# State layer's lead: token halves through to the step's product, the gate sum on GpSimd inside the scan, and three of seven diagonals on ScalarE

## The diff under test

- The inner channels' input products of the first token half become pieces of their own (`m_in`), and the taps, tanh, silu and inner product (`m_dbl` 0 and 1) are made by token half. The step's product is issued by halves too, its tanh stays at full width. The result of the inner product goes to a tile of its own.
- The second z product, the columns of C and their copies move to the start of the scan; warm-up matmuls of the lead are dropped.
- The silu of z, one VectorE operation in the lead before, becomes a product and a sum on GpSimd, each 128x1024, after drive 26.
- The diagonals of the first three turned states are made by ScalarE, four activations of 128x128 each, in two parts; GpSimd makes the other four, after drives 10, 14, 18 and 22. The diagonal of D is made much earlier, in job 0.
- The first transposition of the layer (`m_norm` 0) stands one step later, behind the last product of job 0.

```diff
--- before.py
+++ after.py
@@ -115,8 +115,10 @@
         NSC, NDC, NBR = 8, 2, 8
         TURNED = (1, 3, 5, 7, 9, 11, 13)
         PLAIN = tuple(n for n in range(NS) if n not in TURNED)
-        EARLY_DIAGS = 1
-        DIAG_AFTER = {4: 1, 7: 2, 10: 3, 13: 4, 16: 5, 19: 6}
+        ACT_DIAGS = 3
+        DIAG_AT = {4 * k + 3 + part: (k, part) for k in range(ACT_DIAGS) for part in range(2)}
+        DIAG_AFTER = {10: 3, 14: 4, 18: 5, 22: 6}
+        Z_SILU_AFTER = 26
         ROWS_BY_DMA = ((2, 3), (3, 4), (4, 6), (6, 8), (8, 10), (10, 12), (12, 14), (14, 16))
         TOP_PARTS = 6
         QUANT_PARTS = 12
@@ -161,8 +163,8 @@
             + [(END + (0, 1, 1, 2, 3, 4, 5, 6)[c], "att_turn", c) for c in range(8)]
             + [(END + (2, 4, 6, 8)[c], "omix", c) for c in range(J)]
             + [(END + (4, 6, 8, 9)[j], "out_rows", j) for j in range(J)],
-            "mamba": [(-5, "m_norm", 0), (6, "m_norm", 1)] + [((7, 8, 9, 12)[c], "m_xz", c) for c in range(2 * HALVES)]
-            + [(14, "m_dbl", 0), (16, "m_cols", 0)] + [(17 + 2 * c, "m_dt", c) for c in range(HALVES)] + [(25, "m_out", 0), (27, "m_out", 1)],
+            "mamba": [(-4, "m_norm", 0), (6, "m_norm", 1)] + [(-3 + c, "m_in", c) for c in range(HALVES)] + [((7, 8, 9, 22)[c], "m_xz", c) for c in range(2 * HALVES)]
+            + [((10, 14)[c], "m_dbl", c) for c in range(2)] + [(21, "m_cols", 0)] + [(17 + 2 * c, "m_dt", c) for c in range(HALVES)] + [(25, "m_out", 0), (27, "m_out", 1)],
         }
         IN_STEP = {"vmix": 0, "vturn": 1, "den_turn": 1.5, "att": 2, "mix_turn": 3.2, "pq": 3.4, "pk": 3.5, "att_turn": 4, "omix": 5, "out_rows": 6}
         AT = {(what, c): u for pieces in PIECES.values() for u, what, c in pieces}
@@ -170,7 +172,7 @@
                        key=lambda piece: (piece[0], IN_STEP.get(piece[1], 3), piece[1:]))

         AFTER_UNITS = ("att_turn", "omix", "out_rows")
-        BY_DVE = {"pq", "pk", "m_dbl", "m_cols", "den_rows", "att_turn", "out_rows", "f_lin", "f_att", "m_out"}
+        BY_DVE = {"pq", "pk", "m_dbl", "den_rows", "att_turn", "out_rows", "f_lin", "f_att", "m_out"}

...
@@ -186,10 +188,13 @@
         LEAD_BANK |= {("pq", p): TB for p in range(2)} | {("pk", p): TB + 1 for p in range(2)}
         LEAD_BANK |= {(what, c): (EB, EB + 1, SB + 2, SB + 1)[c] for what in ("value", "value_turn") for c in range(4)}
         LEAD_BANK |= {("vmix", c): EB + c % 2 for c in range(NMIX)}
-        MAMBA_BANK = {("m_norm", 0): 2, ("m_norm", 1): 3, ("m_dbl", 0): 1, ("m_cols", 0): 0, ("m_dt", 0): EB, ("m_dt", 1): EB + 1,
+        MAMBA_BANK = {("m_norm", 0): 2, ("m_norm", 1): 3, ("m_dbl", 0): 1, ("m_dbl", 1): 2, ("m_cols", 0): 0, ("m_dt", 0): EB, ("m_dt", 1): EB + 1,
                       ("m_out", 0): EB, ("m_out", 1): EB + 1}
-        MAMBA_BANK |= {("m_xz", c): (EB, EB + 1, TB, TB + 1)[c] for c in range(2 * HALVES)}
+        MAMBA_BANK |= {("m_in", c): EB + c for c in range(HALVES)}
+        MAMBA_BANK |= {("m_xz", c): (0, TB + 1, TB, TB + 1)[c] for c in range(2 * HALVES)}
         HELD = {("pq", 0): 3, ("pk", 0): 2, ("pq", 1): 1, ("pk", 1): 1}
+        ACT_HELD = {("m_in", 1): 9, ("m_xz", 2): 11, ("m_cols", 0): 1}
+        IN_SCAN = {("m_cols", 0), ("m_xz", 3)}
         last_in, act_takes, dve_takes = {}, {}, {}
         for k, (g, what, c, n) in enumerate(order):
...
@@ -339,7 +344,8 @@
         w_taps = region_b[:, 6 * S:7 * S].rearrange("p (k c) -> p k c", k=CONV)
         mb["C_diag"] = region_a[:, :].rearrange("p (n j c) -> p n j c", j=J, c=P)
         mb["stateT"] = split(region_b[:, 2 * S:4 * S], 2)
-        mb["dt_low"] = mb["nT"][0:RANK, :]
+        mb["dbl"] = region_b[:, 7 * S:]
+        mb["dt_low"] = mb["dbl"][0:RANK, :]
         mb["D_diag"] = split(region_b[:, 5 * S + P // 2:5 * S + P // 2 + HALVES * P], HALVES)
...
@@ -618,24 +627,20 @@
                             for h in range(2):
                                 if u == M_NORM_AT[h][1]:
                                     layer_norm_power(pool, "m_ln", mb, n, h)
-                            if u == CONV_AT:
-
-                                wait_taken(pool, "m_xz", 0, 0)
-                                pool.wait_ge(sem("w_halved"), 2)
-                                pool.tensor_tensor(mb["D_diag"],
-                                                   ident[:, :].rearrange("p (h c) -> p h c", h=1).broadcast_to([P, HALVES, P]),
-                                                   D_sb[:, :].rearrange("p (h c) -> p h c", c=1).broadcast_to([P, HALVES, P]),
-                                                   ALU.mult).then_inc(sem("D_diag"), 1)
                             if u == SCAN_AT:
-                                wait_taken(pool, "m_cols", 0, 0)
-                                for k in range(EARLY_DIAGS):
-                                    state_diagonal(k)
                                 pool.wait_ge(sem("dtx"), HALVES)
                                 for v in range(UN):
                                     if v not in DVE_DRIVES:
                                         drive(pool, v, sem("drive_pool"))
                                     if v in DIAG_AFTER:
+                                        wait_taken(pool, "m_cols", 0, 0)
                                         state_diagonal(DIAG_AFTER[v])
+                                    if v == Z_SILU_AFTER:
+                                        wait_taken(pool, "m_xz", 2, 0)
+                                        wait_taken(pool, "m_xz", 3, 0)
+                                        pool.tensor_tensor(mb["y"], mb["y"], mb["zs"], ALU.mult).then_inc(sem("z_times_tanh"), 1)
+                                        pool.wait_ge(sem("z_times_tanh"), 1)
+                                        pool.tensor_tensor(mb["zs"], mb["zs"], mb["y"], ALU.add).then_inc(sem("z_silu"), 1)
...
                                 pool.tensor_tensor(w_taps.rearrange("p k c -> p c k"), w_rows,
                                                    w_in[:, P:2 * P].rearrange("p (c k) -> p c k", k=1).broadcast_to([P, P, CONV]),
                                                    ALU.mult).then_inc(sem("taps"), 1)
+                                pool.wait_ge(sem("w_halved"), 2)
+                                pool.tensor_tensor(mb["D_diag"],
+                                                   ident[:, :].rearrange("p (h c) -> p h c", h=1).broadcast_to([P, HALVES, P]),
+                                                   D_sb[:, :].rearrange("p (h c) -> p h c", c=1).broadcast_to([P, HALVES, P]),
+                                                   ALU.mult).then_inc(sem("D_diag"), 1)
...
+                def inner_product(bank, a):
+
+                    pe.wait_ge(sem("w_halved"), 2)
+                    for h in range(HALVES):
+                        pe.wait_ge(sem("conv_silu"), HALVES * a + h + 1)
+                        ins = pe.matmul(bank[:, tokens_of(a)], w_x[:, h, :], mb["conv"][:, h, tokens_of(a)],
+                                        start=(h == 0), stop=(h == HALVES - 1))
+                    return ins
+
+                def step_product(bank, c, a):
+
+                    pe.wait_ge(sem("dt_low"), a + 1)
+                    return pe.matmul(bank[:, tokens_of(a)], w_dt[:, c * P:(c + 1) * P], mb["dt_low"][:, tokens_of(a)],
+                                     start=True, stop=True)
...
@@ -826,20 +850,22 @@
                                             stop=(e == E // 2 - 1))
                     elif what == "m_xz":
                         wait_taken(pe, "m_norm", 1, n)
-                        ins = input_product(bank, c, HALF_S)
+                        if c == 3:
+                            input_product(bank, c, tokens_of(0))
+                        ins = input_product(bank, c, slice(HALF_S - CONV + 1 if c == 0 else HALF_S, S))
+                    elif what == "m_in":
+                        wait_taken(pe, "m_norm", 0, n)
+                        pe.wait_ge(sem("params"), 16 * 10)
+                        ins = input_product(bank, c, tokens_of(0))
                     elif what == "m_dbl":
-                        pe.wait_ge(sem("w_halved"), 2)
-                        for h in (1, 0):
-                            pe.wait_ge(sem("conv_silu"), HALVES - h)
-                            ins = pe.matmul(bank, w_x[:, h, :], mb["conv"][:, h, :], start=(h == 1), stop=(h == 0))
+                        ins = inner_product(bank, c)
                     elif what == "m_cols":
                         for j in range(J):
                             for h in range(HALVES):
                                 ins = pe.matmul(bank[:, j * NS:(j + 1) * NS], mb["conv"][:, h, j * P:(j + 1) * P],
                                                 w_x[:, h, RANK + NS:XD], start=(h == 0), stop=(h == HALVES - 1))
                     elif what == "m_dt":
-                        pe.wait_ge(sem("dt_low"), 1)
-                        ins = pe.matmul(bank, w_dt[:, c * P:(c + 1) * P], mb["dt_low"], start=True, stop=True)
```

(190 more changed lines are left out.)

38 lines of the change are left out of this document (15 added, 23 removed).

## The computation

```python
x = x + 0.5 * L0_ffn(layernorm(x))       # x: 8 x 512 x 128
x = x + L0_attn(layernorm(x))
x = x + 0.5 * L0_ffn(layernorm(x))
x = x + 0.5 * L1_ffn(layernorm(x))       # attention with chosen experts ("job" 0)
x = x + L1_attn(layernorm(x))            # the state layer ("mamba")
x = x + 0.5 * L1_ffn(layernorm(x))       # "job" 1

def L1_attn(x):                          # 256 inner channels, 16 states, 4 taps, rank 64
    x_branch, z_branch = split(x @ W_in, 2)
    x_conv = silu(causal_depthwise_conv(x_branch, conv_w) + conv_b)
    x_dbl = x_conv @ W_x
    dt_low, Bm, Cm = x_dbl[:, :64], x_dbl[:, 64:80], x_dbl[:, 80:]
    dt = max(sigmoid(dt_low @ W_dt + b_dt) * 0.099 + 0.001, 1e-4)
    A = -exp(A_log)
    # over the tokens t
    h = exp(dt[t, :, None] * A) * h + (dt[t] * x_conv[t])[:, None] * Bm[t]
    y[t] = sum(h * Cm[t], axis=-1)
    y = (y + x_conv * D_param) * silu(z_branch)
    return y @ W_out
```

## The kernel as it stood

| | before |
|---|---|
| time, median of 3 | 399.18 us |
| profiled execution: its own time, span of the slowest core | 400.82 us, 399.1 us |
| spans of the 8 cores | 394.0 to 399.1 us |
| granted clock of TensorE, by core | 0.979 to 0.996 |
| busy: PE, DVE, ACT, POOL | 360.9, 296.5, 254.5, 95.0 us |
| 200 to 210 us: PE, DVE, ACT, POOL busy | 6.16, 6.77, 5.55, 3.87 of 10 us |
| 210 to 256 us (scan): PE, DVE, ACT, POOL busy | 42.47, 44.64, 26.56, 41.36 of 46 us |
| granted clock, 187 to 262 us | 1.00 |

### Profiler output for the unedited kernel

How to read it: one execution, slowest core, us unless ns; L and a number is a source line. 1 busy time by engine, 2 the same in 40 slices (tenths; PEclk the granted TensorE clock), 3 DMA queues, 4 the chain that set the end, 5 groups by cost and what they waited for, 6 DMA issues and landing times.

```text
span 399.1 us, 9613 instructions; the slowest of 8 cores (394.0 to 399.1 us)
## 1 busy us (share of the span) xinstructions
PE 360.9 (90%) x3728; PEld 251.4 (63%) x3728; DVE 296.5 (74%) x512; ACT 254.5 (64%) x575; POOL 95.0 (24%) x112
## 2 busy tenths in 40 slices
PE   2697887999999999999968999887899999999997
PEld 0367555666676766688634656455566767776687
DVE  4964969876899876544569999879876899877542
ACT  1144327888889998811455655227888889998711
POOL 3120220000000392000139999110000000491000
PEclk9998999899999999999999999999999999999999
DMA  5700000300000000000044110000300000000000
GB/s 130 167 15 2 0 2 3 54 1 2 2 2 2 2 2 2 0 3 2 2 96 168 58 53 0 2 2 1 54 2 2 2 2 2 2 2 2 0 3 28
DMA packets 18668, 8.73 MB, mean 22 GB/s; under 512 B 11632, under 2 KB 17328, under 8 KB 18624
## 3 DMA queue, kind: packets, MB, share of 16 engines
q1 hardware_dynamic: 16624, 7.40, 7.4%
q10 hardware_dynamic: 2000, 0.72, 0.8%
HBM read 7.30 MB, written 0.82 MB: 20 GB/s over the span
## 4 chain that ended last, share of the span: by engine, by line
PE 68%; DVE 13%; issue 7%; POOL 5%; ACT 4%; DMA 3%; SPq 0%; DVEq 0%; ACTq 0%; POOLq 0%
PE ps L708 15%; PE ps L677 14%; PE ps L695 7%; PE ps L722 5%; PE ps L660 5%; PE ps L819 4%; PE ps L792 4%; POOL arena L481 4%; PE ps L825 2%; DVE arena L1367 2%; PE ps L718 2%; DMA region_c<-rows_d 1%; PE ps L870 1%; PE ps L888 1%; DMA x_main<-in_L_attn_x_dram 1%
## 5 line engine op out<-in xcount | busy, mean ns | idle before, releaser
L1191 DVE TENSOR_REDUCE nmax<-ps 128x2 f32<-128x1024 f32 x64 | 78.3, 1224 | 29.5 <-PE ps L677 29.1
L1006 ACT ACTIVATE prob<-ps,nmax 128x512 f32<-128x512 f32 x128 | 87.5, 693 | 3.0 <-DVE nmax L1191 2.7
L560 POOL TENSOR_TENSOR arena<-chosen_o,token_of 128x512 f32<-128x512 f32 x32 | 32.9, 1071 | 163.0 <-DVE chosen_o L1282 163.0
L677 PE MATMUL ps<-qk 64*128 64x512 f32 x384 | 62.0, 427 | 2.2 <-ACT prob L1006 1.2
L708 PE MATMUL ps<-probT,v_sb 128*64 128x256 f32 x512 | 62.3, 385 | 0.0
L269 DVE COPY probT<-ps 128x512 f32<-128x512 f32 x64 | 43.6, 682 | 6.9 <-PE ps L695 6.9
L695 PEld LDWEIGHTS ps<-ident,prob 64*128 64x128 f32 x1024 | 41.5, 138 | 11.2 <-issue 3.1
L677 PEld LDWEIGHTS ps<-qk 64*128 64x128 f32 x384 | 31.1, 184 | 27.3 <-issue 12.5
L1143 ACT ACTIVATE probT<-ps 128x512 f32<-128x512 f32 x64 | 38.5, 602 | 13.7 <-PE ps L695 13.6
L708 PEld LDWEIGHTS ps<-probT,v_sb 128*64 128x64 f32 x512 | 34.3, 136 | 15.9 <-issue 0.3
L695 PE MATMUL ps<-ident,prob 64*128 64x64 f32 x1024 | 42.5, 222 | 0.7 <-issue 0.7
(11 more groups left out here) (213 smaller groups left out, 569.0 us busy)
## 6 DMA issues: line engine op xcount, KB each, us to landing
region_c<-rows_d SPq DMA_DIRECT2D x6, 512.0 KB, 5.2
region_c<-in_L_ffn_Wq_dram SPq DMA_DIRECT2D x1, 512.0 KB, 13.2
region_c<-in_L_ffn_Wk_dram SPq DMA_DIRECT2D x1, 512.0 KB, 14.3
gates_d<-gate_o SPq DMA_DIRECT2D x2, 256.0 KB, 2.3
chosen_o<-gates_d SPq DMA_DIRECT2D x2, 256.0 KB, 4.2
region_c<-rows_d SPq DMA_DIRECT2D x2, 256.0 KB, 5.5
x_main<-in_L_attn_x_dram SPq DMA_DIRECT2D x2, 128.0 KB, 3.5
region_c<-in_L_ffn_Wv_dram ACTq DMA_DIRECT2D x1, 256.0 KB, 7.3
```

The source lines that it names most:

```text
L560: pool.tensor_tensor(diag_o[:, b * GB:(b + 1) * GB, o], per_token.rearrange("p g (t e) -> p g t e", t=1).broadcast_to([P, GB, TM, E]), tok ...
L677: ins = pe.matmul(ps[:, SB + 2 * w % 4 + o, :], qk[o * DH:(o + 1) * DH, p % 2, 0, l, j * P:(j + 1) * P], qk[o * DH:(o + 1) * DH, p % 2, 1, ...
L1006: act.activation(prob[:, v % NB, :], ps[:, SB + v % 4, :], ACT.Exp, bias=nmax[:, p, j, o:o + 1], accum_out=den[:, p, j, o:o + 1]).then_inc ...
L1191: dve.tensor_reduce(nmax[:, p, j, :], ps[:, SB + 2 * w % 4:SB + 2 * w % 4 + 2, :], X, ALU.max, negate=True).then_inc(sem("row_max"), 1)
```

## Timing with the edit

New time over old: 0.9952, so close to no change.

| | before | changed |
|---|---|---|
| time, median | 399.36 us (20 runs) | 397.95 us (20 runs) |
| ratio to before, 95% interval | 1 | 0.9952 (0.9940 to 0.9964) |
| profiled execution, span of the slowest core | 399.1 us (core 3) | 396.3 us (core 7) |
| statistics of half 1 to those of half 2 | 5.00 us | 4.00 us |
| statistics of half 2 to the first scan | 17.49 us | 14.55 us |

The account below looks back on a forecast made before the run. The prediction took the second token half to bound the lead and GpSimd's queue to hold drive 27 until 245.0 us. Gains of 4.4 us (lead) and 1.5 (scan), less some 2.4, made 3.4: 395.8 us, range 393.8 to 398.0.

Parts of the forecast that it names:

- The lead: State layer before the first scan: halved operations start the tanh about 4.5 us earlier and the first drive 4.4 us earlier.
- width term: In the lead's taps and silus: 256-element operations were estimated at 0.4 to 0.45 us each.
- the forecast's end of the taps: In the lead, the taps were to end near 195.3 us, ahead of the inner product near 197.5 us.
- TensorE's warm matmuls as a burden in the lead: In the lead before the change, 2.74 us of warm matmuls stood in TensorE's queue ahead of the step's first tanh.
- Diagonals off GpSimd: In the scan, GpSimd's diagonals at 1.1 us each held VectorE back by about 1.5 us; four stay on GpSimd.
- the ScalarE work fits between the decays: In the scan, ScalarE's diagonals fall into steps without turned states and fit; no separate size given.
- The gate sum on GpSimd: Ahead of drive 27: two 128x1024 operations at 2.3 us each, 4.6 us, giving back some 2.4 us.
- from the last scan to the end nothing was to change: Scans from 27 to the end keep their 5.65 us, the last starting near 250.5 us instead of 253.9.
- The strongest way to a slower time: TensorE's clock falls to half in the lead and ScalarE's work delays decays, about 402 us; slower overall had chance 0.06.
- The second part of that way: In the scan, ScalarE's extra work late in each step delays the two-buffer decays, some 0.3 us in 24 steps.

## Review

### Why the prediction held, and where its steps missed

The forecast was 395.8 us, a gain of 3.4 us, most likely within 1%. The measured 397.95 us lies within its range, 393.8 to 398.0, but at the very top, and the sum was 1.5 us too hopeful on a gain of 1.9 us. **Main cause of the outcome:** the scan starts 3.9 us earlier and would run 1.9 us shorter, and the gate's two operations on GpSimd take 3.9 of these 5.9 us back: 3.1 in the scan, by a stall in front of scan 27, and 0.8 behind it, through TensorE's clock. With the gate's two GpSimd operations merely put behind the last drive the kernel took 394.29 us, a ratio of 0.9863 to before instead of 0.9952.

1. *The lead, forecast at 4.4 us.* Right in its mechanism, 0.5 us too large. The scan starts 22.49 us after the first half's statistics before and 18.55 us after the change: 3.94 us. The forecast's width term was too low: a 256-wide tap took 0.51 us, not 0.40 to 0.45, which is 0.2 to 0.3 us over three taps. The rest lay ahead of the taps: they start 1.77 us after the second half's copy, where the forecast's end of the taps leaves about 1.5.
2. *TensorE's warm matmuls as a burden in the lead.* The forecast named these 2.74 us among what stood in TensorE's queue ahead of the tanh. They were no burden. Taking them alone out of the kernel before made it 2.6 us slower (402.37 us, ratio 1.0066): TensorE then idled 2.22 us, the granted clock fell from 1.00 to 0.50 on five of the eight cores, and there products of the lead ran at 1.2 GHz. Where the clock held, dropping them was worth 0.11 us. In the changed kernel the first half's products stand in that place: TensorE is busy all of 195 to 198 us at a clock of 1.00 on its slowest core, and the way from the second half's statistics to the first scan takes 14.54 to 14.56 us on all eight cores. No run put the warm matmuls back into the changed kernel.
3. *Diagonals off GpSimd, forecast at 1.5 us in the scan.* Right, and 0.4 us low. First to last scan was 46.93 us before, and with the gate sum at the end it measured 44.99 us: 1.94 less. With all seven diagonals back on GpSimd as well it was 47.81 us, of which about 1 us comes from a first diagonal that stood in the way of the drives only there. That the ScalarE work fits between the decays was right: the longest stall of VectorE but the one ahead of scan 27 is 0.23 us on the slowest core.
4. *The gate sum on GpSimd, forecast at 4.6 us of its time and 2.4 us given back.* Right in place (scan 27) and in price: two operations of 2.39 and 2.35 us, 4.8 us with the gap between them. What it gave back was 0.7 us too low: a stall of 2.83 us, and 3.08 us of the scan in all (48.07 us, against 44.99 with the two operations behind the last drive). Part of this is a slip in the forecast's sum: by its own terms VectorE would have reached scan 27 at 242.3 us (248.24 us, where it started before, less 4.4 and 1.5) and not near 243, so that with drive 27 ending at 245.0 us the sum would have given back 2.7 us and come to a gain of 3.2 us. The same work on VectorE was one operation of 1.23 us before. The Trainium skill ("GPSIMD Engine Reference", section 4.1, Engine selection) has GpSimd about half as fast as VectorE for elementwise operations of two inputs; this trace agrees, 2.39 us against 1.23 for the same 128x1024.
5. *The step that failed: from the last scan to the end nothing was to change.* It got 0.8 us longer: 4.68 us from last scan to gating instead of 3.87 (0.5 to 0.9 us longer on seven cores, no longer on one). The stall that was forecast on VectorE also stops TensorE, which waits for the same state (idle 2.42 us). Its clock then fell to 0.50, and the sums were not done when VectorE was. With three matmuls on TensorE in that gap, and VectorE's stall left as it was (2.93 us), the clock stayed at 1.00 and the distance was 3.86 us again. The Trainium skill says in "TensorE: Matmul & The Clock Gate", Part 1, that "the default state is throttled, and activity releases the throttle"; the trace agrees here, with a full clock while TensorE was fed and half clock after it had idled 2.42 us.
6. *The strongest way to a slower time was a clock that falls in the lead.* The clock did fall, to 0.50 between about 202 and 206 us on the slowest core, but only around the first scan (202.03 us), where VectorE doesn't wait for the scan's first products (3.56 us instead of 1.95). TensorE is recorded as busy in all of 195 to 202 us there, so what lowered the clock at this place is open. On one other core, 1, where the clock was 0.50 from 202 to 208 us, a decay came late and VectorE lost 1.09 us, but about half of that came out of the later stall (2.36 us instead of 2.8 to 3.1). The main loss came at the other end of the scan. The second part of that way, decays held back by some 0.3 us in 24 steps, didn't happen.

The pieces add up: 1.00 and 2.94 us gained before the first scan, 1.14 lost in the scan (1.94 gained, 3.08 given back), 0.81 lost behind it, 1.99 us in all, against 1.9 us measured. Beside the forecast's terms (4.4 and 1.5 gained, 2.4 given back) that is 0.5 us less, 0.4 more, 0.7 more given back, and 0.8 that wasn't in it. The first two misses cancel, which is luck, and the range held the rest by 0.05 us.

Not shown by a run: how much of the lead's 3.94 us each of the halved operations brings. Shown is that leaving the warm matmuls out of the kernel before brings none of it (at best 0.11 us), and that the new place of the first transposition brings 0.17 us at most: with that transposition a step earlier again, the statistics of the second half came 1.0 us later and the scan still only 0.17 us, since in the changed kernel VectorE had a tap, waiting for ScalarE, in its queue ahead of the normalisation.

### What to carry to other kernels

When work is moved to an engine that feeds the critical one, ask not only whether its total fits but where its queue has slack: the same 4.8 us cost a stall of 2.83 us before the fifth drive from the end and nothing behind the last, because its result was needed only at the end. A wait on one engine can cost more than its own length when TensorE waits on it too: read the granted clock in the stretch behind each idle time of TensorE. Before dropping matmuls that "only warm", check that something else fills their place; here they carried 2.6 us in the kernel before, while the changed kernel's lead kept a clock of 1.00 up to 198 us without them on seven cores (0.97 on the eighth).

### What the runs showed of the hardware that was not expected

- The fall of the clock differs by core for one and the same schedule. Without the warm matmuls the statistics of the second half to the first scan took 17.38 us on three cores (clock 1.00 throughout), 19.0 on three (0.50 for about 3 us, then 1.00 again) and 20.7 on two (0.50 to the end of the lead), with the same idle time of 2.22 us ahead of the inner product on all eight. The whole kernel follows the slowest core.
- A fall of TensorE's clock that costs little in one kernel can cost more in the next: with the gate sum at the end, first to last scan took 44.80 to 45.98 us by core. On core 0 the clock was 0.50 from 200 to 204 us and 0.67 from 204 to 208, the first turned state (pair 2) came late, ScalarE stood 1.92 us for it in front of a decay, and VectorE lost 1.11 us. In the changed kernel the later stall hides about half of such a loss: on core 1 it was 1.09 us, and first to last scan took 48.62 us, against 48.07 to 48.15 on the others.
- A VectorE tap of half the width took two thirds of the time (0.51 against 0.77 us). Two halves one after the other would take 1.02 us, so such a split pays only where the first half runs in time that was idle.
